# Alternating the logit transposes of the second half with the dispatch transposes of the first half in a soft mixture-of-experts stage

## The chip, the cores and the metric

The kernel runs on one core of one Trainium2 chip, written directly for its engines: PE (TensorE), DVE (VectorE), ACT (ScalarE), POOL (GpSimd) and SP (SyncE). The metric is the device time of one execution in microseconds, lower is better. Each engine runs its own instruction list in order; semaphores join them.

## The reference

Eight batches of 512 positions go through a frequency tokenizer, get 32 text rows appended (544 rows of 192 numbers), then pass one attention layer and one soft mixture-of-experts layer. The change lies in the last:

```
logits = einsum('bnd,esd->bnes', x, phi)          # 544 x 1024 for each batch
dispatch = softmax(logits, axis=1)                # over the 544 rows
combine = softmax(logits.reshape(B, N, E * S))    # over the 1024 slots
slots = einsum('bnd,bnes->besd', x, dispatch)
h = gelu(einsum('besd,edh->besh', slots, w1) + b1)
y = einsum('besh,ehd->besd', h, w2) + b2
out = einsum('besd,bnes->bnd', y, combine)
```

## The kernel before

Three phases follow one another: tokenizer, attention, experts (`ffn_phase`). The expert phase is a loop over the 8 batches. `ffn_order()` returns one list of units, and PE, ACT and DVE each walk that same list: PE makes the unit's matmuls or transposes, ACT and DVE do for each unit what reads it. A unit's result goes to one of four PSUM slots, `slots[at[u] % 4]`, so unit k may start on PE only when the unit four places earlier has been read by its last reader (`slot_free`, `released`).

The 544 rows are five row tiles t = 0 to 4 (the last has 32 rows). The 1024 slots of the experts are eight tiles m = 0 to 7, in two halves of four tiles (512 columns). The units, in the names of the code:

- `L t,a`: logits of row tile t, half a. Five matmuls of 512 columns. DVE takes the row maximum (L1254), ACT copies the logits out (L1181) and releases the slot.
- `LT m`: the logits of slot tile m transposed, five transposes (L1370), so that the softmax over rows runs along the free axis. PE waits for the copies of all five `L` units of the half. DVE takes the maximum (L1275), then ACT writes the exponentials to `disp` with their sum (L1185) and releases the slot. After `LT 5`, `LT 6` and `LT 7` DVE also takes inverses of the sums (`done`), and DVE or POOL scales the tiles (L1060).
- `DT t,a`: the scaled dispatch weights of half a transposed back, four transposes (L1385). ACT copies the rounded value out (L1196; for t = 4 first also a second copy, L1195), then DVE subtracts it from the slot to get the low part (L1270) and releases the slot.
- `SL d,a`: the slot inputs of half a, 13 matmuls of 512 columns. PE waits until the low parts of all five `DT` units of that half are written.
- `CT m`: transposes of the combine weights (L1376), copied out by DVE (L1281).
- `H`, `Y`, `O`, `TR`: first and second expert matmul, output, and the transposes of the next batch's rows.

On ACT there is one more piece of work that belongs to no unit of its own. It stands in ACT's walk right behind the unit `LT 7`:

```
for i in (range(NTILE) if u == ("LT", NM - 1) else ()):
    tq = TQ[i]
    maxc.wait(act, b, 1)
    act.activation(comb[0:tq, i, :], logit[0:tq, i, :], ACT.Exp, bias=nmc[0:tq, i:i + 1],
                   accum_out=sumc[0:tq, i:i + 1]).then_inc(comb_ok.sem, 1)
```

These are the five exponentials of the combine weights, each over 1024 columns (L1214). The `DT t,1` units of the second half write over the logits that they read, and so ACT waits for them there; `CT` on PE waits for all five.

Of the kernel before, what the change touches and what calls it, by code (L numbers as in the profile page):

```python
# [28 lines left out]
NTILE = len(TQ)  # L29
# [16 lines left out]
NM = ES // P  # L46
# [902 lines left out]
def ffn_order():  # L949

    order = [("L", t, 0) for t in range(NTILE)]
    order += [("L", 0, 1), ("LT", 0), ("LT", 1), ("LT", 2), ("L", 1, 1), ("LT", 3), ("L", 2, 1), ("L", 3, 1), ("L", 4, 1)]
    order += [("DT", t, 0) for t in range(NTILE)]
    order += [("LT", 4), ("LT", 5), ("LT", 6), ("LT", 7), ("SL", 0, 0), ("SL", 1, 0)]
    order += [("DT", t, 1) for t in range(NTILE)]
    order += [("CT", 0), ("CT", 1), ("CT", 2), ("SL", 0, 1), ("CT", 3), ("CT", 4), ("SL", 1, 1)]  # L960
    order += [("CT", 5), ("CT", 6), ("CT", 7)]
    for e in range(NE):
        order += [("H", e, 0), ("H", e, 1)] + ([("Y", e - 1)] if e else [])
    return order + [("TR", 0), ("TR", 1), ("Y", NE - 1)] + [("O", t) for t in range(NTILE)]


def ffn_phase(nc, sem, h, shared_rows, aps):


    phi0_d, phi1_d, w1a_d, w1b_d, b1_d, w2_d, b2_d, out_d = aps  # L970
    order = ffn_order()
    NU = len(order)
    at = {u: i for i, u in enumerate(order)}
# [518 lines left out]
```

## Time and profile before

| | |
|---|---|
| time, median of 3 runs | 2471.61 us (2471.46 to 2472.91) |
| the profiled execution: own time / span of its trace | 2472.48 us / 2470.7 us |
| busy share of the span: PE, DVE, ACT, POOL | 95%, 71%, 59%, 10% |
| mean granted TensorE clock (1 is full speed) | 0.991 |
| expert phase | 8 batches, 87.94 us each, ends the span |

Times in the trace count from the start of the span. A busy PE is not PE at its peak, since matmuls overlap; the start of the next instruction tells more than the duration of one. The batch whose rows are shown below starts at 2026.81.

### The profile page before, as it was taken

The page shows a single profiled execution, that of the slowest core. Times are in us where ns is not written, and L with a number is a line of the kernel's source. Part 1 is how long each engine was busy: PE and PEld are TensorE (multiplying, and loading weights), DVE is VectorE, ACT ScalarE, POOL GpSimd, SP SyncE. Part 2 cuts the span into 40 slices and gives each one's busy share as a digit, 9 for nine tenths or more (in the row PEclk, how much of TensorE's full clock was granted, in tenths as well). Part 3 has the DMA queues.
Part 4 walks back from the last instruction along what each step waited for, and adds up shares of the span by engine and source line. Part 5 has one row for each costly group of instructions (what it writes and reads, how often), then busy time and mean ns, then how long its engine had stood idle before and what let it go on. Part 6 is the DMA issues. An engine that isn't in the chain of part 4 may idle for free. (4 is left out here: it accounts for less than half of the span.)

```text
span 2470.7 us, 44102 instructions
## 1 busy us (share of the span) xinstructions
PE 2337.3 (95%) x15832; PEld 2193.6 (89%) x15832; DVE 1748.1 (71%) x3195; ACT 1445.6 (59%) x2966; POOL 248.0 (10%) x370
## 2 busy tenths in 40 slices
PE   8999999997999999999999999999599999999999
PEld 8999999997998989899898889989497798789788
DVE  8998888894777878777877877787536535644643
ACT  4444443453777877777777778777535435434542
POOL 0000000011120111111111111111101001000100
PEclk9999999998999999999999999999799999999999
DMA  3000000002223223232222222222300000000000
GB/s 147 22 17 21 17 17 21 17 20 66 65 53 70 50 68 70 47 71 52 66 57 68 63 52 66 57 61 65 119 3 5 7 7 0 7 7 0 7 7 7
DMA packets 67951, 101.42 MB, mean 41 GB/s; under 512 B 24944, under 2 KB 29552, under 8 KB 66544
## 3 DMA queue, kind: packets, MB, share of 16 engines
q1 hardware_dynamic: 67824, 99.73, 15.8%
q8 instruction: 79, 1.29, 0.2%
q14 instruction: 48, 0.39, 0.1%
HBM read 26.49 MB, written 3.34 MB: 12 GB/s over the span
## 5 line engine op out<-in xcount | busy, mean ns | idle before, releaser
L322 PE MATMUL tok_acc<-tok_w,tok_feat 128*128 128x192 f32 x3456 | 564.7, 327 | 10.2 <-ACT tok_feat L259 10.2
L322 PEld LDWEIGHTS tok_acc<-tok_w,tok_feat 128*128 128x128 f32 x3456 | 563.0, 190 | 11.5 <-issue 10.4
L700 ACT ACTIVATE at_pt_h<-at_bank 128x512 fp32r<-128x512 f32 (+2 forms) x576 | 303.4, 542 | 103.9 <-PE at_bank L904 65.1
L778 DVE TENSOR_REDUCE at_negmax<-at_slot 128x1 f32<-128x544 f32 (+1 forms) x432 | 308.5, 717 | 64.8 <-PE at_slot L883 49.9
L785 DVE TENSOR_TENSOR at_pt_l<-at_bank,at_pt_h 128x512 fp32r<-128x512 f32 (+1 forms) x432 | 281.1, 655 | 78.9 <-ACT at_pt_h L700 75.2
L904 PE MATMUL at_bank<-ident,at_prob 128*128 128x128 f32 (+1 forms) x1920 | 289.0, 274 | 25.8 <-DVE at_pt_h L785 16.1
L693 ACT ACTIVATE at_prob<-at_slot,at_negmax 128x544 f32<-128x544 f32 x384 | 272.2, 709 | 44.6 <-DVE at_negmax L778 41.3
L916 PE MATMUL at_o<-at_pt_h,at_v_s 128*128 128x272 f32 x960 | 264.6, 309 | 0.0
L904 PEld LDWEIGHTS at_bank<-ident,at_prob 128*128 128x128 f32 (+1 forms) x1920 | 210.3, 131 | 54.9 <-issue 44.6
L657 POOL TENSOR_TENSOR h<-at_scaled,h 128x192 f32<-128x192 f32 (+1 forms) x288 | 162.6, 593 | 944.7 <-issue 944.7
L882 PE MATMUL at_slot<-at_k_s,at_q_s 128*128 128x272 f32 x768 | 227.8, 316 | 26.6 <-ACT at_prob L693 16.9
L259 ACT ACTIVATE tok_feat<-tok_turn 128x1024 f32<-128x1024 f32 x96 | 101.6, 1058 | 228.1 <-PE tok_acc L322 203.3
L883 PE MATMUL at_slot<-at_k_z,at_q_s 128*128 128x272 f32 x768 | 206.9, 288 | 0.0
L919 PE MATMUL at_o<-at_pt_l,at_v_s 128*128 128x272 f32 x768 | 204.4, 288 | 0.0
L221 DVE SCALAR_TENSOR_TENSOR tok_turn<-tok_x,tok_freq,tok_whole 128x512 f32<-128x512 f32 x240 | 174.6, 769 | 41.9 <-ACT tok_feat L262 20.8
L882 PEld LDWEIGHTS at_slot<-at_k_s,at_q_s 128*128 128x128 f32 x768 | 144.9, 189 | 37.8 <-ACT at_prob L693 25.0
L916 PEld LDWEIGHTS at_o<-at_pt_h,at_v_s 128*128 128x128 f32 x960 | 174.4, 188 | 4.0 <-DVE at_pt_h L785 1.3
L936 PE MATMUL at_slot<-at_wo,at_o_s 128*128 128x192 f32 x768 | 142.6, 329 | 6.4 <-ACT at_o_s L704 6.4
L883 PEld LDWEIGHTS at_slot<-at_k_z,at_q_s 128*128 128x128 f32 x768 | 145.3, 189 | 0.0
L919 PEld LDWEIGHTS at_o<-at_pt_l,at_v_s 128*128 128x128 f32 x768 | 145.1, 189 | 0.0
L1304 DVE TENSOR_TENSOR ff_y<-ff_slot,ff_b 128x192 f32<-128x192 f32 x64 | 19.9, 353 | 172.4 <-PE ff_slot L1414 172.4
L1207 ACT ACTIVATE ff_hid<-ff_slot,ff_b 128x256 f32<-128x256 f32 x192 | 73.5, 481 | 111.0 <-PE ff_slot L1333 111.0
(187 smaller groups left out, 4660.5 us busy)
## 6 DMA issues: line engine op xcount, KB each, us to landing
at_k_s<-at_qk_h SPq DMA_DIRECT2D x196, 136.0 KB, 2.4
at_q_s<-at_qk_h SPq DMA_DIRECT2D x98, 136.0 KB, 2.4
at_q_s<-at_q_l SPq DMA_DIRECT2D x98, 136.0 KB, 2.4
at_k_z<-at_k_l SPq DMA_DIRECT2D x98, 136.0 KB, 2.4
tok_x<-in_x_dram SPq DMA_DIRECT2D x40, 256.0 KB, 2.6
tok_w<-in_w_tok_dram SPq DMA_DIRECT2D x4, 1152.0 KB, 9.4
out_dram<-h SPq DMA_DIRECT2D x8, 384.0 KB, 2.7
at_stage<-in_w_qkv_dram SPq DMA_DIRECT2D x2, 1152.0 KB, 11.2
```

The source lines that it names most:

```text
L221: dve.scalar_tensor_tensor(turn[:, s, jj, :], x[:, c, :], freq[:, j:j + 1], whole[:, jj, :], ALU.mult, ALU.subtract).then_inc(turn_ok.sem, 1)
L322: last = pe.matmul(acc[t][:, 0:D], feat[:, s, kind, jj, t * P:(t + 1) * P], w[:, k, :], start=(k == 0), stop=(k == NKU - 1))
L657: pool.tensor_tensor(row, scaled[0:TQ[t], n % 2, t - 2, :], row, ALU.add).then_inc(pool_added.sem, 1)
L693: act.activation(dst.rearrange("p (a n) -> p a n", a=2), slot_view(slot_of[step], tq, HALF), ACT.Exp, bias=negmax[0:tq, n, i:i + 1], accum ...
L700: last = act.activation(dst, src, ACT.Copy)
L778: dve.tensor_reduce(negmax[0:tq, n, i:i + 1], slot_view(slot_of[step], tq, HALF), AXXY, ALU.max, negate=True).then_inc(max_ok.sem, 1)
L785: last = dve.tensor_tensor(dst, src, high.bitcast(F32), ALU.subtract)
L882: pe.matmul(slot[0:tq, a, 0:HALF], q_s[:, par, e, q], k_s[:, par, e, k], start=True, stop=False)
L883: last = pe.matmul(slot[0:tq, a, 0:HALF], q_s[:, par, e, q], k_z[:, par, e, k], start=False, stop=True)
L904: last = pe.transpose(bank[0:kw, t * P:(t + 1) * P], prob[:, n % 2, t, (i - 1) * P:(i - 1) * P + kw], ident[:, :])
L916: last = pe.matmul(o_ps[:, a, 0:HALF], v_s[:, t, n, :], pt_h[:, t, q], start=(t == 0), stop=(t == NTILE - 1))
L919: last = pe.matmul(o_ps[:, a, 0:HALF], v_s[:, t, n, :], pt_l[:, t, q], start=False, stop=False)
```

## The change

Only the list that `ffn_order()` returns is changed. The five `DT t,0` and the four `LT 4` to `LT 7` stood as two blocks; they now alternate, beginning with `LT 4`. All three engines walk the new list.

```diff
-    order += [("DT", t, 0) for t in range(NTILE)]
-    order += [("LT", 4), ("LT", 5), ("LT", 6), ("LT", 7), ("SL", 0, 0), ("SL", 1, 0)]
+    for t in range(NTILE):
+        order += [("LT", NM // 2 + t)] if t < NM // 2 else []
+        order.append(("DT", t, 0))
+    order += [("SL", 0, 0), ("SL", 1, 0)]
```

Written out, the nine units between `L 4,1` and `SL 0,0`:

```
before: DT 0,0  DT 1,0  DT 2,0  DT 3,0  DT 4,0  LT 4  LT 5  LT 6  LT 7
after:  LT 4  DT 0,0  LT 5  DT 1,0  LT 6  DT 2,0  LT 7  DT 3,0  DT 4,0
```

The number of units, the slot of every unit outside these nine, and every instruction's shape stay as they are.

## Rows read from the trace of the kernel before

**Rows 1.** The waits of PE in the expert phase: engine, line, releaser, total us, times, longest.

```profile
PE ff_slot L1333 <- ACT ff_disp L1185: 7.6, 8, 1.0
```

**Rows 2.** The chain that ended last, two starts of a batch: start us, us, what.

```profile
2026.81 4.85 PE ff_slot L1333 x20
...
2114.75 4.85 PE ff_slot L1333 x20
```

**Rows 3.** Timeline of PE in that batch: start us, us, instructions, count, [idle before, releaser].

```profile
2034.50 1.83 PE L1370 MATMUL ff_slot<-ident,ff_logit 128*128 128x128 f32 x15 [0.53 <-ACT ff_logit L1181]
...
2041.92 1.07 PE L1385 MATMUL ff_slot<-ident,ff_disp 128*128 128x128 f32 x8 [0.41 <-DVE ff_disp L1060]
...
2049.50 0.47 PE L1333 MATMUL ff_slot<-ff_dt,ff_hn_h 128*128 128x512 f32 x1 [0.95 <-ACT ff_disp L1185]
...
2055.64 1.47 PE L1385 MATMUL ff_slot<-ident,ff_disp 128*128 128x128 f32 x12
...
2061.49 0.47 PE L1333 MATMUL ff_slot<-ff_dt,ff_hn_h 128*128 128x512 f32 x1 [0.30 <-DVE ff_rows_or_low L1270]
```

**Rows 4.** Timeline of ACT in the same batch, same columns.

```profile
2033.78 0.57 ACT L1181 ACTIVATE ff_logit<-ff_slot 32x512 f32<-32x512 f32 x1
...
2042.31 1.17 ACT L1181 ACTIVATE ff_logit<-ff_slot 128x512 f32<-128x512 f32 x2 [1.35 <-DVE ff_nmh L1254]
2043.39 2.01 ACT L1196 ACTIVATE ff_dt<-ff_slot 128x512 fp32r<-128x512 f32 x4
...
2048.31 0.71 ACT L1185 ACTIVATE ff_disp<-ff_slot,ff_nmd 128x544 f32<-128x544 f32 x1 [1.50 <-DVE ff_nmd L1275]
...
2049.01 0.70 ACT L1185 ACTIVATE ff_disp<-ff_slot,ff_nmd 128x544 f32<-128x544 f32 x1
...
2051.40 1.14 ACT L1214 ACTIVATE ff_comb<-ff_logit,ff_nmc 128x1024 f32<-128x1024 f32 x1
...
2057.07 2.00 ACT L1196 ACTIVATE ff_dt<-ff_slot 128x512 fp32r<-128x512 f32 x4
2059.29 0.59 ACT L1195 ACTIVATE ff_rows_or_low<-ff_slot 32x512 fp32r<-32x512 f32 x1 [0.23 <-PE ff_slot L1385]
2059.89 0.59 ACT L1196 ACTIVATE ff_rows_or_low<-ff_slot 32x512 fp32r<-32x512 f32 x1
```

**Rows 5.** Timeline of DVE in the same batch, same columns.

```profile
2035.27 1.99 DVE L1275 TENSOR_REDUCE ff_nmd<-ff_slot 128x1 f32<-128x544 f32 x3 [0.23 <-PE ff_slot L1370]
...
2044.00 2.48 DVE L1270 TENSOR_TENSOR ff_rows_or_low<-ff_slot,ff_dt 128x512 fp32r<-128x512 f32 x4 [0.93 <-ACT ff_dt L1196]
...
2047.55 1.35 DVE L1275 TENSOR_REDUCE ff_nmd<-ff_slot 128x1 f32<-128x544 f32 x2
...
2052.36 0.71 DVE L1060 TENSOR_SCALAR ff_disp<-ff_disp,ff_rd 128x544 f32<-128x544 f32 x1
...
2056.56 0.69 DVE L1291 TENSOR_TENSOR ff_s1l<-ff_slot,ff_s1h 128x512 fp32r<-128x512 f32 x1
...
2060.51 0.68 DVE L1270 TENSOR_TENSOR ff_rows_or_low<-ff_slot,ff_rows_or_low 32x512 fp32r<-32x512 f32 x1 [0.36 <-ACT ff_rows_or_low L1196]
```

**Rows 6.** PE by stretch: from:to, length, PE busy (count), granted clock, DMA share, GB/s.

```profile
590.90:597.10 6.20, 6.12 (x20) 0.50 0.00 0
1746.10:1750.80 4.70, 4.69 (x11) 0.50 1.04 428
1753.20:1757.60 4.40, 0.00 (x0) 1.00 0.18 75
1758.00:1765.30 7.30, 0.00 (x0) 0.50 0.00 0
1765.30:1771.30 6.00, 5.81 (x17) 0.50 0.00 0
2041.60:2049.40 7.80, 5.53 (x40) 1.00 0.00 0
2049.40:2055.60 6.20, 6.10 (x26) 1.00 0.00 0
```

## The prediction, made before the changed kernel was run

> **What bounds the kernel now.** I read the chain that ended last first, for the length of a batch: two starts of the same unit are 87.94 us apart [rows 2], and eight such batches end the span. From `SL 0,1` (2061.49) on to the next batch PE is the chain almost alone. So whatever moves the start of `SL 0,1` moves the batch by the same amount, and the batch sum is multiplied by 8. Then I read the waits of PE: its longest repeated one is before the slot matmuls `SL 0,0`, on an exponential of ACT, once in each of the 8 batches and at most 1.0 us [rows 1]. Last I read the timelines of PE, ACT and DVE side by side around the nine units that are reordered, because PE is not the bound there. In the 7.80 us between the last matmul of `L 4,1` and `SL 0,0` (2049.50) it is busy for 5.53 us with 40 transposes [rows 6] and idle for 2.27.
>
> What the reader should see is how the two neighbours work today. ACT and DVE go through five `DT` units in a pipeline: ACT copies one every 0.48 us, (2.01 - 0.58) / 3, and DVE follows every 0.60 us [rows 4, 5]. Then they go through four `LT` units in a pipeline in the other direction, DVE first. And the block of five combine exponentials on ACT, from 2051.40 to 2057.07, 5.67 us [rows 4], runs beside the 26 matmuls of `SL 0,0` and `SL 1,0`, from 2049.50 to 2055.64 [rows 3]. Today only `DT t,1` and what is behind it wait for it.
>
> **The change, step by step.** No instruction is added or removed; only order changes, on three engines, and no DMA is issued in the stretch. I take times in the shown batch, leaving all up to `L 4,1` as it is.
>
> 1. *The start.* `LT 4` needs the logit copy of `L 4,1`, which ends at 2042.31 + 1.17 = 2043.48 [rows 4]. The same handoff earlier took from 2033.78 + 0.57 to 2034.50, 0.15 us [rows 3, 4]. So `LT 4` starts at 2043.63. The three transposed tiles `LT 0` to `LT 2` had their first maximum begin 0.77 us after their first transpose [rows 3, 5], so the maximum of `LT 4` begins at 2044.40. Before the change PE filled this time with `DT 0,0` to `DT 2,0`; now these stand behind `LT 4`. PE begins the nine units 1.7 us later than before (2041.92), which is part of the sum in step 3.
>
> 2. *The alternation on ACT and DVE.* DVE's list is now: maximum of `LT 4`, low part of `DT 0,0`, maximum of `LT 5`, low part of `DT 1,0`, and so on. ACT's is: exponential of `LT 4`, copy of `DT 0,0`, exponential of `LT 5`, and so on. In an `LT` ACT waits for DVE; in a `DT` DVE waits for ACT. Each engine takes its list in order, so the two hand one token to and fro and never work at the same time. One pair costs: maximum to exponential 0.76 (2047.55 to 2048.31), exponential to next ACT instruction 0.70 (2048.31 to 2049.01), copy to low part 0.61 (2043.39 to 2044.00), low part to next DVE instruction 0.60 [rows 4, 5]. That is 2.67 us. PE has nine transposes in a pair, some 1.2 us by 5.53 / 40 each [rows 6], and a slot comes free each time one pair earlier, so PE does not lengthen it. The inverses and scalings of tiles 4 to 7 fall into DVE's waits for ACT and cost nothing here; without that cover the two scalings that are DVE's would cost 0.71 us each [rows 5], 1.4 us. The exponential of `LT 7` starts at 2044.40 + 3 x 2.67 + 0.76 = 2053.17, and ACT is past it at 2053.87. Before it was 2051.40.
>
> 3. *The combine exponentials.* They are bound to the place behind `LT 7` in ACT's walk. Before, all `DT t,0` were ahead of `LT 7`; now `DT 3,0` and `DT 4,0` are behind it. So their copies queue behind 5.67 us of exponentials: the copy of `DT 3,0` starts at 2053.87 + 5.67 = 2059.54. The two copies of `DT 4,0` start at 2060.02 and 2060.62 (0.48, then 0.60 as from 2059.29 to 2059.89 [rows 4]); the low part 0.62 later at 2061.24 (2059.89 to 2060.51 [rows 4, 5]); `SL 0,0` 0.98 after that (2060.51 to 2061.49 [rows 3, 5]), at 2062.22. It needs the low parts of all five, and nothing else on PE can pass it. Before it started at 2049.50. The delay is **12.72 us**. Bounds of this: if handoffs are all a little quicker or slower than in these rows, I estimate 1 us either way over some twenty of them.
>
> 4. *What comes back.* The second half's transposes used to find ACT in the exponentials until 2057.07. Now ACT is free. The next limit is the low part of `SL 1,0` on DVE, which begins at 2056.56; the first low part of `DT 0,1` can follow 0.60 us later, at 2057.16 in old time, against 2057.07 + 0.61 = 2057.68 [rows 4, 5]. The rest of that train follows it through the PSUM slots. So **0.5 us** comes back, in a range of 0 to 0.8.
>
> 5. *The clock.* This cost has no instruction of its own. `DT 4,0` can be transposed once the exponential of `LT 6` is done, at 2044.40 + 2 x 2.67 + 0.76 + 0.90 = 2051.4 plus a handoff, so PE has nothing left from about 2052.3 to 2062.2, some 10 us. In the trace PE stood still from 1753.2; the granted clock was 1.00 until 1757.6 and 0.50 (1.2 GHz instead of 2.4) from 1758.0 on [rows 6]. A gap of 10 us thus ends at half clock. Back at work, PE was held at 0.50 for 6.2, 4.7 and 6.0 us in the three restarts of the trace [rows 6], mean 5.6 us. At half clock 11 matmuls took 4.69 us, 0.426 each; at full clock the 26 of the slot stage took 6.10, 0.235 each [rows 6]. In 5.6 us PE loses 5.6 x (1 - 0.235 / 0.426) = **2.5 us**, between 2.1 and 2.8 for the three restarts. `SL 0,0` and `SL 1,0` are 26 matmuls in a row, so the loss is on the chain in full.
>
> The clock gate is also where the Trainium skill speaks against this change. TensorE: Matmul & The Clock Gate, section "HAM oscillation — how this bites in real kernels", says that waits which empty TensorE make it restart at 1.2 GHz each time, and prices the loss at the throttled time times (1 - 1.2/2.4). The trace agrees in kind, as the stretch from 1753.2 shows [rows 6]. By that page 5.6 us of half clock would cost 2.8 us instead of my 2.5, and the kernel would end 2.4 us later than I say, an estimate from the page's rule.
>
> **The sum.** 12.72 - 0.5 + 2.5 = 14.7 us in a batch, 8 batches 117.8 us. The profiled execution took 2472.48 us, 0.87 above the median of 2471.61, which is inside the spread of the runs. So 2590.3 for it and 2589.4 against the median; I say **2590**.
>
> **Rivals.**
>
> *The clock stays high (A).* The transposes count as work and the gap turns out shorter than I think. For it: clock 1.00 through the sparse 7.8 us from 2041.6 to 2049.4 with only 40 transposes [rows 6]. Against: no instruction at all for 10 us. Then 12.2 x 8 = 97.8 on top: 2569.
>
> *ACT and DVE overlap in the alternation (B).* If something let a maximum run ahead of a low part, a pair would cost only what the busier engine has in it, 0.60 + 0.60 = 1.2 us instead of 2.67. The exponentials would end 4.4 us earlier, 10.3 us in a batch: 2554. Only the order in the list speaks against, and that is strict.
>
> *The clock stays low longer (C).* If it stays at 0.50 through all 26 matmuls they take 26 x 0.426 = 11.1 instead of 6.1 us, 5.0 lost instead of 2.5: 20 us more, 2609. The longest slow stretch of the trace, 6.2 us [rows 6], speaks against.
>
> *Faster (D).* The alternation starts the exponential of `LT 4` at 2045.2, where it was at 2048.31 [rows 4], and frees the slots of the next units earlier; PE's 2.27 us of idle time in the stretch could all go: 18.2 us less, 2453. This decides only if `SL 0,0` starts before 2049.50, for which the copies of `DT 3,0` and `DT 4,0` would have to pass the combine exponentials on ACT. Nothing in the list lets them.
>
> *No difference (E).* The moved units would have to be wholly hidden; `SL 0,0` has no slack, as PE waits right before it in all batches [rows 1].
>
> **How the numbers follow.** Chances: forecast 0.76, A 0.08, C 0.07, B 0.05, D 0.03, E 0.01. The likeliest case alone spans 2580 to 2600 (1 us each way of handoffs and 0.3 of clock, times 8). The range 2566 to 2604 takes in A and leaves out C, B, D and E, 0.16. About 0.2% (5 us) is what a measurement of this kernel can tell from no change. Faster is D, 0.03; same is E, 0.01; all others are slower, 0.96.
>
> **What would show it.** In the timeline of ACT: maxima of DVE and exponentials of ACT 2.67 us apart, and the copies of `DT 3,0` and `DT 4,0` behind the five combine exponentials. On PE: one wait of about 10 us before `SL 0,0` in each batch, released by the low part (L1270) and no longer by L1185, then granted clock 0.50 for about 5.6 us. The batch becomes 102.7 us long. Wrong would be: a gap under 9 us, a wait elsewhere, a full clock behind the gap, or the start of `SL 0,1` recovering more than 0.5 us.

## The result and the profile after

The changed kernel takes 2587.5 us (median of 4 runs, 2587.08 to 2589.86) against 2471.53 us for the kernel before. The ratio is 1.0467, 95% interval 1.0455 to 1.048: slower, by 116.0 us, or 14.5 us for each of the eight batches. The forecast was 2590. The profiled execution took 2587.08 us. In the changed kernel's file all lines of the expert phase stand two higher: the slot matmuls of L1333 are L1335, the exponentials L1185 and L1214 are L1187 and L1216, the copy L1196 is L1198, the low part L1270 is L1272, the maximum L1275 is L1277.

The waits of PE in the expert phase (line, releaser, total us, times, longest):

```profile
PE ff_slot L1335 <- DVE ff_rows_or_low L1272: 82.3, 16, 10.0
```

This answers to [rows 1]. The wait before the slot matmuls has become ten times as long, and its releaser is the low part, no more the exponential. Sixteen waits are two a batch: eight of 10 us and eight of 0.3 us before `SL 0,1`, which were there before.

The chain that ended last, for one batch of the changed kernel, against [rows 2]:

```profile
2171.56 4.85 PE ff_slot L1335 x20
...
2206.95 8.51 PE ff_slot L1335 x26
...
2220.68 3.27 PE ff_slot L1335 x13
...
2273.95 4.85 PE ff_slot L1335 x20
```

A batch is 102.39 us instead of 87.94. From `SL 0,1` to the next batch it takes 53.27 us, and took 53.26. All the difference lies ahead of `SL 0,1`, which starts 49.12 us into the batch instead of 34.68: 14.44 us. (To lay this batch over the one shown before, take off 144.75.)

PE in that batch (start us, us, instructions, count, [idle before, releaser]), against [rows 3]:

```profile
2188.38 0.74 PE L1372 MATMUL ff_slot<-ident,ff_logit 128*128 128x128 f32 x5 [2.12 <-ACT ff_logit L1183]
2188.96 0.63 PE L1387 MATMUL ff_slot<-ident,ff_disp 128*128 128x128 f32 x4
...
2191.01 0.74 PE L1372 MATMUL ff_slot<-ident,ff_logit 128*128 128x128 f32 x5 [0.44 <-ACT ff_disp L1187]
...
2196.37 0.60 PE L1387 MATMUL ff_slot<-ident,ff_disp 128*32 128x128 f32 x4 [0.84 <-ACT ff_disp L1187]
2206.95 0.77 PE L1335 MATMUL ff_slot<-ff_dt,ff_hn_h 128*128 128x512 f32 x1 [9.98 <-DVE ff_rows_or_low L1272]
...
2215.29 1.48 PE L1387 MATMUL ff_slot<-ident,ff_disp 128*128 128x128 f32 x12
```

The same stretch on ACT, against [rows 4], and on DVE, against [rows 5]:

```profile
2189.91 0.71 ACT L1187 ACTIVATE ff_disp<-ff_slot,ff_nmd 128x544 f32<-128x544 f32 x1 [1.68 <-DVE ff_nmd L1277]
...
2190.62 0.59 ACT L1198 ACTIVATE ff_dt<-ff_slot 128x512 fp32r<-128x512 f32 x1
2192.59 0.71 ACT L1187 ACTIVATE ff_disp<-ff_slot,ff_nmd 128x544 f32<-128x544 f32 x1 [1.39 <-DVE ff_nmd L1277]
...
2198.66 1.14 ACT L1216 ACTIVATE ff_comb<-ff_logit,ff_nmc 128x1024 f32<-128x1024 f32 x1
...
2204.31 0.57 ACT L1198 ACTIVATE ff_dt<-ff_slot 128x512 fp32r<-128x512 f32 x1
...
2205.51 0.59 ACT L1198 ACTIVATE ff_rows_or_low<-ff_slot 32x512 fp32r<-32x512 f32 x1
```

```profile
2189.15 0.72 DVE L1277 TENSOR_REDUCE ff_nmd<-ff_slot 128x1 f32<-128x544 f32 x1 [1.34 <-PE ff_slot L1372]
2191.24 0.69 DVE L1272 TENSOR_TENSOR ff_rows_or_low<-ff_slot,ff_dt 128x512 fp32r<-128x512 f32 x1 [1.36 <-ACT ff_dt L1198]
2191.85 0.71 DVE L1277 TENSOR_REDUCE ff_nmd<-ff_slot 128x1 f32<-128x544 f32 x1
...
2204.91 0.69 DVE L1272 TENSOR_TENSOR ff_rows_or_low<-ff_slot,ff_dt 128x512 fp32r<-128x512 f32 x1 [5.31 <-ACT ff_dt L1198]
2206.12 0.68 DVE L1272 TENSOR_TENSOR ff_rows_or_low<-ff_slot,ff_rows_or_low 32x512 fp32r<-32x512 f32 x1 [0.52 <-ACT ff_rows_or_low L1198]
...
2216.21 0.69 DVE L1293 TENSOR_TENSOR ff_s1l<-ff_slot,ff_s1h 128x512 fp32r<-128x512 f32 x1
2216.82 2.47 DVE L1272 TENSOR_TENSOR ff_rows_or_low<-ff_slot,ff_dt 128x512 fp32r<-128x512 f32 x4
```

Read the two together. Maximum 2189.15, exponential 2189.91, copy 2190.62, low part 2191.24, next maximum 2191.85: when one engine works the other idles, 1.3 to 1.4 us each time. A round takes 2.70 us. Then from 2198.66 ACT is in the combine exponentials and DVE idles 5.31 us for a copy.

PE of the changed kernel by stretch (from:to, length, busy (count), granted clock, DMA share, GB/s), against [rows 6]:

```profile
2188.30:2196.90 8.60, 5.44 (x40) 1.00 0.00 0
2197.00:2198.00 1.00, 0.00 (x0) 1.00 0.00 0
2198.20:2206.90 8.70, 0.00 (x0) 0.50 0.00 0
2206.90:2211.70 4.80, 4.75 (x11) 0.50 0.00 0
2211.80:2215.30 3.50, 3.50 (x17) 1.00 0.00 0
```

The clock fell 1.2 us after the last transpose and stayed at 0.50 for 4.8 us of matmuls. In all eight batches it came back 4.8 to 4.9 us after the slot matmuls had begun. In seven of them it fell 1.1 to 1.2 us into the gap. In the second batch it fell earlier, while the transposes were still being made and PE had never been idle for more than 0.84 us between them:

```profile
1881.10:1887.30 6.20, 4.29 (x32) 1.00 0.00 0
1887.60:1890.10 2.50, 2.06 (x8) 0.50 0.00 0
```

### The profile page after: what moved, and what is told of

It is laid out like the page before. It is cut to its first block and busy times, and to the rows that moved or that the text cites. A ratio compares the mean times of both kernels' runs of the same rounds, so it can differ in the third digit from the quotient of the medians.

```text
span 2585.3 us, 44102 instructions
## 1 busy us (share of the span) xinstructions
PE 2354.2 (91%) x15832; PEld 2206.8 (85%) x15832; DVE 1743.8 (67%) x3195; ACT 1449.2 (56%) x2966; POOL 248.1 (10%) x370
## 3 DMA queue, kind: packets, MB, share of 16 engines
HBM read 26.49 MB, written 3.34 MB: 12 GB/s over the span
```

## The experiments

Each ran beside the kernel before (2471.5 to 2472.2 us on these chips). "Offset" below is the start of `SL 0,0` after the start of its batch: 22.69 us before, 35.39 in the changed kernel. "Slot matmuls" is the time of the 26 on the chain: 6.3 us at full clock, 8.51 in the changed kernel.

**e1_comb_last.** The combine exponentials behind `DT 4,0`:

```diff
-                    for i in (range(NTILE) if u == ("LT", NM - 1) else ()):
+                    for i in (range(NTILE) if u == ("DT", NTILE - 1, 0) else ()):
```

> The changed order, with the five combine exponentials of ACT bound to the place behind DT 4,0 instead of behind LT 7. Theory (alternation 7.05 us, exponentials on the path 5.65 us, clock 2.2 us, 0.5 us given back): the slot matmuls start 5.65 us earlier in each batch. If the clock stays full over the gap of 4.3 us that PE still has, a batch is 94.5 us and the kernel takes 2524 us; if the clock falls in all batches as in the changed kernel, 96.7 us and 2542 us. Rival (the place of the exponentials is covered, the alternation alone costs all): no change from the changed kernel, 2587 us.

Measured 2542.0 us (2541.0 to 2542.99), ratio 1.0282 (1.0265 to 1.0299). The chain of one batch:

```profile
2052.08 4.85 PE ff_slot L1335 x20
2081.83 9.08 PE ff_slot L1335 x26
```

Offset 29.75, so the place of the exponentials alone is worth 35.39 - 29.75 = 5.64 us a batch; 29.75 - 22.69 = 7.06 us remain, which is the alternation. (Two of the seven batches whose start the chain shows have 30.1 instead of 29.75.) The rival falls. The slot matmuls took 7.7 to 9.1 us, so the clock was low for a part of them in all eight batches though PE now waited only 3.9 to 4.3 us.

**e2_act_swapped.** As e1, and ACT takes each pair the other way round:

```diff
+    act_order = list(order)
+    for t in range(NTILE - 1):
+        i = act_order.index(("LT", 4 + t))
+        act_order[i], act_order[i + 1] = act_order[i + 1], act_order[i]
...
-                for u in order:
+                for u in act_order:
```

> As the run before, and ACT alone takes each pair the other way round: the copy of DT t,0 ahead of the exponential of LT 4+t. PE and DVE keep the changed order. Theory (the two engines hand one token to and fro): with the swap the copy no longer waits for the exponential and a pair costs 1.2 to 1.5 us instead of 2.68; the slot matmuls start about 3.2 us later than in the kernel before instead of 12.7, PE never waits over 3 us and the clock stays full; 2471.5 + 8 x 2.7 = 2493 us. Rival (pairs are slow because of PE or of the PSUM slots): the pair stays at 2.7 us and the time at that of the run before, 2524 to 2542 us.

Measured 2506.94 us (2506.14 to 2508.05), ratio 1.0141 (1.0124 to 1.0158). The maxima on DVE:

```profile
2149.89 0.72 DVE L1281 TENSOR_REDUCE ff_nmd<-ff_slot 128x1 f32<-128x544 f32 x1 [1.34 <-PE ff_slot L1376]
...
2151.60 0.71 DVE L1281 TENSOR_REDUCE ff_nmd<-ff_slot 128x1 f32<-128x544 f32 x1
...
2152.89 0.71 DVE L1281 TENSOR_REDUCE ff_nmd<-ff_slot 128x1 f32<-128x544 f32 x1
...
2154.40 0.71 DVE L1281 TENSOR_REDUCE ff_nmd<-ff_slot 128x1 f32<-128x544 f32 x1
```

Three rounds in 4.51 us, 1.50 each instead of 2.70, with PE's and DVE's lists and the PSUM slots as they were. That the rounds were slow because each engine waited for the other's last piece is thereby shown. Offset 26.03, 3.34 later than before, as expected (3.2). But the time is 14 us above what was expected, and the stretches of PE show a part of the reason:

```profile
2149.10:2155.40 6.30, 5.14 (x40) 1.00 0.00 0
2155.40:2158.30 2.90, 0.00 (x0) 0.99 0.00 0
2158.50:2161.60 3.10, 3.10 (x8) 0.50 0.00 0
2161.80:2166.00 4.20, 4.20 (x20) 1.00 0.00 0
```

After an idle of only 2.95 us the slot matmuls ran 3.3 us at half clock. The 26 took 7.7 to 7.9 us in every batch. The clock did not always fall inside the gap: over the eight batches it fell between 0.5 us before and 1.0 us after the slot matmuls began.

**e9_swapped_filled.** That reason was tested by filling the gap of e2 with transposes that nobody reads:

```diff
+                        for i in range(22 if u == ("SL", 0, 0) else 0):
+                            pe.transpose(out[:, 0:P], disp[:, i % 4, 0:P], ident[:, :])
                         hn_low.wait(pe, b, NTILE)
```

> The run with the swapped pairs on ACT (2507 us, where 2493 was expected; its slot matmuls came on time but ran at half clock after a gap of only 2.95 us), with 22 transposes that nobody reads put into that gap on PE, 2.6 us of work. Theory (the missing 14 us are the clock alone): clock 1.00 at the slot matmuls, 26 of them in 6.1 to 6.3 us instead of 7.7 to 7.9, a batch of 90.7 us, 2494 us. Rival (something else in the swapped run costs the 14 us): 2507 us or more.

Measured 2498.61 us (2497.65 to 2499.83), ratio 1.0111 (1.0094 to 1.0128). The 26 slot matmuls took 6.3 us in all eight batches. Batches were 90.85 us where the expectation was 90.7, and 91.67 where the clock fell earlier, within the alternation:

```profile
2145.90:2148.90 3.00, 3.00 (x16) 0.50 0.00 0
2149.30:2154.50 5.20, 4.14 (x37) 1.00 0.00 0
2154.60:2160.70 6.10, 6.10 (x26) 1.00 0.00 0
```

At the slot matmuls 1.5 us a batch was won, 12 us in all. But in four of the eight batches the clock now fell within the alternation, at 0.8 us each, so the net gain is 8 us. The clock is thereby shown as the larger part of the missing 14 us; the filling did not remove it everywhere.

**e3_lt7_last.** The order alone, with all of `DT t,0` ahead of `LT 7`:

```diff
     for t in range(NTILE):
-        order += [("LT", NM // 2 + t)] if t < NM // 2 else []
+        order += [("LT", NM // 2 + t)] if t < 3 else []
         order.append(("DT", t, 0))
+    order += [("LT", NM - 1)]
```

> The order alone: LT 4, DT 0, LT 5, DT 1, LT 6, DT 2, DT 3, DT 4, LT 7. All engines walk it, the combine exponentials stay bound to LT 7 and so lie behind all DT t,0 again. Theory: two pairs and a half at 2.68 us, then the copies in a train; the slot matmuls start 4.9 us later than in the kernel before, no PE wait over 4 us before them, the clock stays full, 0.5 us comes back: 4.4 x 8 = 35 us, 2507 us. If only the alternation mattered and not the exponentials, three quarters of the whole cost would stay: 2559 us.

Measured 2531.84 us (2530.89 to 2533.14), ratio 1.0243 (1.0226 to 1.026); 25 us above the expectation and 27 below its rival. The chain:

```profile
1951.75 4.85 PE ff_slot L1336 x20
1979.88 8.88 PE ff_slot L1336 x26
```

The offset is 28.13 here and 27.56 in the batch before it; 22.69 + 4.9 = 27.59 was expected. What was missed is again the clock. It cost most at the slot matmuls: 8.9 us in this batch, 8.3 to 9.0 over the eight, after a wait of 1.7 to 2.0 us. And it cost the 0.57 us of offset, as the first transposes of the alternation ran at half clock:

```profile
1968.60:1971.80 3.20, 3.20 (x16) 0.50 0.00 0
```

Six of the seven batches whose start the chain shows are like this one. Order and exponentials behaved as expected, the clock did not.

**e4_pe_kept_busy.** The changed kernel with `DT 4,0` transposed 14 times over:

```diff
-                        for m in range(NM // 2):
+                        for m in list(range(NM // 2)) * (14 if u == ("DT", NTILE - 1, 0) else 1):
```

> The changed kernel, with the four transposes of DT 4,0 made 14 times over on PE, 52 more transposes or about 6.2 us of work that nobody needs, inside the gap before the slot matmuls. Theory (the gap costs 2.2 us a batch by the clock, beside its own length): the clock stays full, the slot matmuls start as before at 2206.95 in the shown batch and their 26 take 6.1 us instead of 8.3; the kernel gains 17 us, 2570 us. Rival (the slower matmuls are hidden or the extra work is on the path): 2587 us or more.

Measured 2584.46 us (2580.24 to 2589.56), ratio 1.0458 (1.044 to 1.0476), a miss. A gap of 4.3 us remained behind the filling in the batch shown, and 2.3 to 4.3 us over the eight:

```profile
2196.10:2202.30 6.20, 6.20 (x56) 1.00 0.00 0
2202.40:2206.60 4.20, 0.00 (x0) 1.00 0.00 0
2207.90:2210.90 3.00, 3.00 (x9) 0.50 0.00 0
2211.10:2214.50 3.40, 3.40 (x17) 1.00 0.00 0
```

Here the clock fell a microsecond after the matmuls had begun again. The slot matmuls took 6.31 us in two batches, both with a gap of 3.4 us, and 7.85 to 8.71 in six, one of them with a gap of only 2.3 us. Two readings were left: the gap was still too long, or transposes don't hold the clock up.

**e6_fill_transposes** and **e7_fill_matmuls.** The gap filled up to the wait itself, with 80 transposes or with 40 matmuls of 512 columns, each about 9.4 us:

```diff
+                        for i in range(80 if u == ("SL", 0, 0) else 0):
+                            pe.transpose(out[:, 0:P], disp[:, i % 4, 0:P], ident[:, :])
                         hn_low.wait(pe, b, NTILE)
```

```diff
+                        for i in range(40 if u == ("SL", 0, 0) else 0):
+                            pe.matmul(out[:, 0:HS], phi0h[:, 0:P], phi0h[:, 0:HS], start=True, stop=True)
                         hn_low.wait(pe, b, NTILE)
```

> The changed kernel, and PE makes 80 transposes that nobody reads right before its wait in SL 0,0, some 9.4 us of work in a gap of 10 us, so that no gap over 1 us is left before the slot matmuls. Theory T (any PE work keeps the clock up, and the extra transposes of the earlier run left too long a gap behind them): clock 1.00 through the stretch, the 26 slot matmuls take 6.1 us in all batches, 2570 us. Theory M (transposes hold the clock up less than matmuls do): the slot matmuls still run at half clock for part of the time in most batches, 2575 to 2588 us.

> The same gap filled with 40 matmuls of 512 columns that nobody reads, 9.4 us as well. Both theories: clock 1.00 at the slot matmuls, 26 in 6.1 us, 2570 us; the clock term of the prediction is then 2.2 us a batch, 17 us. If the changed kernel's time were not the clock's at all: 2587 us.

Measured 2574.29 us (2572.99 to 2574.81) and 2576.01 us (2571.81 to 2578.26), ratios 1.0414 (1.0398 to 1.043) and 1.0425 (1.0409 to 1.0441). In both the 26 slot matmuls took 6.1 to 6.3 us in all eight batches. So theory M falls, since it wanted slot matmuls at half clock in most batches. T is borne out at the slot matmuls, but not where it expected clock 1.00 through the whole stretch. In four of the eight batches of e6 the clock fell between 0.7 us before and 0.5 us after the first added transpose. In the batch below the added transposes began at 2192.03, and it fell some 0.4 us later:

```profile
2193.00:2194.00 1.00, 1.00 (x6) 0.50 0.00 0
...
2195.00:2196.00 1.00, 1.00 (x7) 0.57 0.00 0
2196.00:2197.00 1.00, 1.00 (x11) 1.00 0.00 0
```

All of these are transposes; the clock rose among them. Some 13 and 11 us are gained on the changed kernel by work that nobody needs. What is left to the expected 2570, 4.3 us in e6, is for the most part batches in which the filling itself ran partly at half clock and held up the slot matmuls: of the seven batches of e6 whose start the chain shows, `SL 0,0` starts 35.4 us into the batch in four, 36.1 in two and 37.0 in one, together 3.0 us late. The 6.0 us left in e7 were not added up.

**e5_comb0_early** and **e8_comb0_and_swap.** These start from the kernel before, in its own order. The first takes up step 4, what the exponentials cost there:

```diff
-                    for i in (range(NTILE) if u == ("LT", NM - 1) else ()):
+                    parts = {("DT", NTILE - 1, 0): (0,), ("LT", NM - 1): range(1, NTILE)}
+                    for i in parts.get(u, ()):
```

The second adds, on ACT alone, `DT 0,0` ahead of `L 4,1`:

```diff
+    act_order = list(order)
+    i = act_order.index(("L", NTILE - 1, 1))
+    act_order[i], act_order[i + 1] = act_order[i + 1], act_order[i]
...
-                for u in order:
+                for u in act_order:
```

> The kernel before, in its own order, and ACT makes the first of the five combine exponentials right behind DT 4,0, where it waits 1.50 us for the maximum of LT 4; the other four stay behind LT 7. Theory (the exponentials hold up the copy of DT 0,1, and the next limit is the low part of SL 1,0 on DVE): the exponentials end 1.13 us earlier, 0.5 us of it reaches the path, 8 x 0.5 = 4 us faster, 2468 us. Rival (the exponentials of ACT are covered in the kernel before): no difference, 2472 us. Rival (the moved exponential delays that of LT 4): slower by up to 8 us.

> As the run before, and ACT alone takes the copy of DT 0,0 ahead of the logit copy of L 4,1, so that the train of low parts on DVE starts about 0.5 us earlier. Theory: the next limit is PE, which makes DT 3,0 only when L 4,1 is copied, so 0.2 to 0.3 us of it reach the slot matmuls: 2 us more than the run before, 2466 us. Rival (the later copy of L 4,1 holds up DT 3,0 as much as it gives): as the run before, 2468 us, or slower than it.

Measured 2468.11 us (2466.57 to 2470.82, 11 runs), ratio 0.9986 (0.9977 to 0.9995), and 2466.49 us (2465.63 to 2468.33, 11 runs), ratio 0.9979 (0.997 to 0.9988). Starts of a batch in e5, then in e8:

```profile
2198.93 4.85 PE ff_slot L1334 x20
...
2286.44 4.85 PE ff_slot L1334 x20
```

```profile
2199.95 4.85 PE ff_slot L1337 x20
...
2287.28 4.85 PE ff_slot L1337 x20
```

87.51 and 87.33 us a batch, against 87.94: 0.43 and 0.61 less. Both beat the kernel before by a little, and e8 is the fastest of the study. The step between the two, 1.6 us, was expected as 2, but it is small beside the spread of the two runs, 2466.57 to 2470.82 and 2465.63 to 2468.33 us.

## Why the prediction came out right

- *Step 1, the start.* `LT 4` was put at 2043.63; 2188.38 - 144.75 is 2043.63. Its maximum was put at 2044.40 and came there.
- *Step 2, the alternation.* 2.67 us a round, measured 2.70 and then 2.68. Why it is so long is shown by e2, where only ACT's list was turned and the round fell to 1.50. Rival B, that the engines overlap by themselves, falls; its 1.2 us a round was also lower than what e2 reached with the swap.
- *Step 3, the exponentials.* 5.67 us forecast, 5.64 by e1. The start of `SL 0,0` was put 12.72 us late and is 12.70. Two handoffs near its end missed and cancelled: the last low part began at 2206.12 - 144.75 = 2061.37, 0.13 us later than forecast, and `SL 0,0` followed it after 0.83 us instead of 0.98. So that the delay agrees to 0.02 us is luck; that it agrees to 0.2 is not. Rivals D and E fall with it.
- *Step 4, what comes back.* 0.5 us forecast. From the first transpose of `DT 0,1` to `SL 0,1` it took 61.49 - 55.64 = 5.85 us [rows 3] and now takes 2220.68 - 2215.29 = 5.39: 0.46. The low parts on DVE now begin 0.61 us behind the one of `SL 1,0` (2216.21, 2216.82), the limit that the forecast named. The run e5 got 0.43 by removing the same hold-up from the kernel before.
- *Step 5, the clock.* 2.5 us forecast, 8.34 - 6.14 = 2.20 measured, from the start of `SL 0,0` to that of `DT 0,1`. The term was a little too large since the clock came back after 4.8 us, near the shortest of the three restarts in [rows 6]; 4.8 x 0.448 is 2.15. That the size came so near is partly luck: in e1, where the gap is 3.9 to 4.3 us, the clock came back between 3 and 6.2 us after the slot matmuls had begun, so three earlier restarts do not fix it. Rivals A and C fall: the 10 us gap did end at half clock and it did not last through the 26 matmuls. The Trainium skill, TensorE: Matmul & The Clock Gate, "HAM oscillation — how this bites in real kernels", would price the same 4.8 us at half their length, an estimate of 2.4 us, which is also near.
- *The sum.* 12.70 + 2.20 - 0.46 = 14.44, times 8 is 115.5 us; the two profiled executions are 114.6 apart and the medians 116.0.

What the prediction had wrong is a premise under step 5 that the changed kernel did not put to the test. From the 4.4 us between the end of work and the fall of the clock in [rows 6] it argued by the length of the gap alone that 10 us end at half clock, and the expectations of e1 to e3 took the same row as what a gap must reach. In the changed kernel the clock fell 1.2 us into the gap, behind 8.6 us of sparse transposes. In one batch it fell among the transposes, before the gap had begun. Gaps of 2.95 us (e2) and 2.0 us (e3) were enough behind such a stretch, and this is the larger part of the 14 and 25 us by which the expectations of e2 and e3 missed. In the kernel before the same 40 transposes stood in 7.8 us at clock 1.00 with a smaller gap behind them.

## What to carry to other kernels

When several in-order engines walk one list, alternating two kinds of unit is only good if both kinds pass through the engines in the same direction. Where one goes DVE then ACT and the other ACT then DVE, in blocks each flows, but interleaved they hand one token to and fro (2.70 us a round here, 1.50 with one engine's list turned). And look for work that hangs on a unit's name, such as the exponentials behind `LT 7`: moving the unit moves that work in front of whatever has been put behind it. A stretch in which PE is made to wait costs its length and can then cost the clock on the matmuls that follow: 12.70 and 2.20 us here, while the wait of 0.95 us in the kernel before left the clock at 1.00.

## What the runs showed of the hardware

- The length of a gap alone does not tell what it costs in clock. Behind dense matmuls the clock held for 4.4 us of idleness [rows 6]; behind sparse transposes it fell after 1.1 to 1.2 us in seven batches of the changed kernel and before the gap in the eighth. That the sparse work before the gap is the reason fits e2 and e3 too, but no run changed that alone.
- With back-to-back transposes the granted clock rose and stayed up: 80 transposes did for the slot matmuls what 40 matmuls of 512 columns did, and in e6 the clock went from 0.50 to 1.00 among nothing but transposes. The Trainium skill, TensorE: Matmul & The Clock Gate, "Part 4: PE-mode transpose", says that the full clock does not engage for transpose mode; these rows, of fp32 transposes, differ from it, and here the measurement decides.
- What exactly makes the clock fall at a given microsecond stays open: e4 had the same list in every batch and kept full clock at the slot matmuls in only two of eight, and not in the one with the shortest gap.
